# Another interleaving of two instruction streams in the woven block of a fused decoder kernel's second phase

### What does this kernel compute?

```python
x = _layernorm(x + _L0_attn_ref(x, ...))            # state-space mixer
x = _layernorm(x + _L0_xattn_ref(x, ctx_768, ...))
x = _layernorm(x + _L0_ffn_ref(x, ...))
x = _layernorm(x + _L1_attn_ref(x, ...))            # phase one ends inside this one
x = _layernorm(x + _L1_xattn_ref(x, ctx_768, ...))  # the "text" stage
x = _layernorm(x + _L1_ffn_ref(x, ...))             # the "mixture" stage
```

```python
def _L1_xattn_ref(x_text, x_vision, ...):
    scores = jnp.einsum('bthd,bghd->bhtg', Q, K) / np.sqrt(DH)
    topv, topi = jax.lax.top_k(scores, K_TOP)       # 32 of 154, 4 heads
    ...
    c_t = jnp.einsum('btg,bgd->btd', attn_mean, V)
    x = layernorm(x_text, g_norm_in, b_norm_in)
    x = x * (1.0 + mod_gate * scale_in) + mod_gate * shift_in
    y = s4d(x, ...)                                 # a product in frequency
    y = y * (1.0 + mod_gate * scale_out) + mod_gate * shift_out
    xt = x_text + y
    h = gelu(layernorm(xt, g_ffn, b_ffn) @ W1 + b1) @ W2 + b2
    return layernorm(xt + h, g_norm_out, b_norm_out)

def _L1_ffn_ref(x, ...):
    for j in range(2):
        gate = xf @ router_W[j] + router_b[j]
        weights = ...                               # softmax over the best 2 of 6 experts
        h = silu(h @ exp_Wg + exp_bg) * h           # per expert, h = xf @ exp_Wup + exp_bup
        combined = jnp.einsum('ne,enh->nh', weights, eo)
        ...                                         # 2 shared experts added
        xf = rmsnorm(xf + z) * norm_w[j]
    return xf
```

### Which lines change?

```diff
     "text": {
-        "tensor": ((0,2), (1,2), (0,5), (1,1), (0,1), (1,1), (0,3), (1,20), (0,1), (1,6), (0,1), (1,2), (0,1),
-            (1,2), (0,2), (1,1), (0,3), (1,2), (0,1), (1,2), (0,1), (1,2), (0,1), (1,4), (0,1), (1,2), (0,1), (1,5),
-            (0,1), (1,1), (0,1), (1,3), (0,1), (1,1), (0,1), (1,2), (0,1), (1,5), (0,1), (1,1), (0,1), (1,4), (0,1),
-            (1,1), (0,1), (1,1), (0,1), (1,1), (0,1), (1,1), (0,9)),
-        "scalar": ((0,2), (1,1), (0,5), (1,1), (0,1), (1,1), (0,2), (1,1), (0,1), (1,1), (0,3), (1,13), (0,1),
-            (1,1), (0,4), (1,1), (0,1), (1,1), (0,1), (1,1), (0,1), (1,5), (0,1), (1,3), (0,1), (1,1), (0,1), (1,1),
-            (0,1), (1,3), (0,1), (1,1), (0,1), (1,1), (0,1), (1,2), (0,1), (1,4), (0,1), (1,1), (0,1), (1,1), (0,2),
-            (1,1), (0,9)),
-        "vector": ((1,2), (0,5), (1,2), (0,5), (1,1), (0,4), (1,2), (0,1), (1,7), (0,1), (1,3), (0,1), (1,1), (0,7),
-            (1,2), (0,1), (1,1), (0,3), (1,2), (0,2), (1,1), (0,1), (1,1), (0,2), (1,1), (0,5), (1,1), (0,2), (1,1),
-            (0,3), (1,3), (0,1), (1,17), (0,2), (1,1), (0,1), (1,1), (0,4), (1,4), (0,3), (1,1), (0,1), (1,2),
-            (0,1), (1,3), (0,1), (1,1), (0,1), (1,1), (0,1), (1,1), (0,8)),
-        "gpsimd": ((0,1), (1,1), (0,15)),
-        "sync": ((1,1), (0,1)),
+        "tensor": ((0,2), (1,2), (0,2), (1,1), (0,2), (1,1), (0,2), (1,2), (0,1), (1,3), (0,2), (1,17), (0,1),
+            (1,2), (0,1), (1,2), (0,1), (1,3), (0,1), (1,1), (0,2), (1,1), (0,3), (1,1), (0,1), (1,1), (0,1), (1,1),
+            (0,1), (1,1), (0,1), (1,2), (0,3), (1,2), (0,1), (1,1), (0,1), (1,3), (0,1), (1,1), (0,1), (1,4), (0,2),
+            (1,4), (0,1), (1,6), (0,2), (1,3), (0,3), (1,1), (0,1), (1,1), (0,1), (1,2), (0,1), (1,1), (0,1), (1,2),
+            (0,1), (1,1)),
+        "scalar": ((0,2), (1,1), (0,2), (1,1), (0,3), (1,2), (0,1), (1,3), (0,1), (1,1), (0,1), (1,1), (0,1), (1,1),
+            (0,1), (1,3), (0,1), (1,2), (0,1), (1,2), (0,2), (1,2), (0,4), (1,1), (0,1), (1,1), (0,1), (1,1), (0,1),
+            (1,1), (0,1), (1,1), (0,2), (1,3), (0,2), (1,2), (0,2), (1,7), (0,2), (1,1), (0,1), (1,1), (0,1), (1,1),
+            (0,1), (1,1), (0,5), (1,3), (0,2), (1,2), (0,1), (1,1)),
+        "vector": ((1,2), (0,2), (1,1), (0,2), (1,1), (0,1), (1,3), (0,1), (1,4), (0,2), (1,2), (0,2), (1,1), (0,1),
+            (1,4), (0,4), (1,1), (0,5), (1,1), (0,4), (1,1), (0,1), (1,1), (0,5), (1,1), (0,2), (1,2), (0,5), (1,1),
+            (0,1), (1,1), (0,1), (1,1), (0,1), (1,2), (0,1), (1,1), (0,1), (1,1), (0,4), (1,4), (0,1), (1,1), (0,1),
+            (1,1), (0,1), (1,2), (0,1), (1,2), (0,1), (1,7), (0,3), (1,1), (0,2), (1,1), (0,1), (1,1), (0,2), (1,2),
+            (0,3), (1,1), (0,1), (1,1), (0,1), (1,1), (0,1), (1,3), (0,1), (1,1), (0,1), (1,2)),
+        "gpsimd": ((1,1), (0,16)),
+        "sync": ((0,1), (1,1)),
     },
```

### What does the profiler show before the change?

How to read it: one execution, slowest core, us unless ns; L and a number is a source line. 1 busy time by engine, 2 the same in 40 slices (tenths; PEclk the granted TensorE clock), 3 DMA queues, 4 the chain that set the end, 5 groups by cost and what they waited for, 6 DMA issues and landing times. The chain is left out here.

```text
span 1697.7 us, 22033 instructions
## 1 busy us (share of the span) xinstructions
PE 1234.7 (73%) x7208; PEld 704.8 (42%) x7208; DVE 1069.6 (63%) x3480; ACT 766.2 (45%) x1637; POOL 151.9 (9%) x214
## 2 busy tenths in 40 slices
PE   4668759478677687593677693666896888689687
PEld 3533436334354334361235462533553354345332
DVE  5555559575477655697792684727854875685544
ACT  4225349443377253492442693125333543434333
POOL 2213000031000130002000000200200020011000
PEclk8658969779789689697577796777897979788888
DMA  2010010100110100102000312000000000000000
GB/s 98 7 49 1 26 68 22 33 24 1 53 62 8 50 0 26 73 16 71 34 3 32 104 31 85 1 0 1 1 1 21 0 0 6 15 0 0 21 1 6
DMA packets 33855, 44.56 MB, mean 26 GB/s; under 512 B 13778, under 2 KB 24260, under 8 KB 32790
## 3 DMA queue, kind: packets, MB, share of 16 engines
q1 hardware_dynamic: 33750, 43.26, 7.6%
HBM read 34.90 MB, written 8.36 MB: 25 GB/s over the span
## 5 line engine op out<-in xcount | busy, mean ns | idle before, releaser
L1402 ACT ACTIVATE a_p<-a_p,a_mn 128x512 f32<-128x512 f32 x192 | 136.8, 715 | 46.7 <-DVE a_mn L1431 46.5
L1431 DVE CUSTOM_DVE_ANT_0 a_p<-ps,nbias 128x512 f32<-128x512 f32 x192 | 125.6, 684 | 45.8 <-PE ps L1355 45.4
L1363 PE MATMUL ps<-k_small,a_p 128*128 128x128 f32 x768 | 121.1, 282 | 3.9 <-DVE a_pt L1331 2.8
L1355 PE MATMUL ps<-a_ks,a_qs 72*128 72x512 bf16 x192 | 76.8, 413 | 48.8 <-DMA a_qs<-q_parts 48.8
L1363 PEld LDWEIGHTS ps<-k_small,a_p 128*128 128x128 f32 x768 | 93.6, 145 | 41.7 <-issue 16.8
L2334 DVE TENSOR_TENSOR e_h<-e_h,e_g 128x512 f32<-128x512 f32 x64 | 45.0, 703 | 101.4 <-ACT e_g L2250 101.2
L2242 ACT ACTIVATE e_h<-ps,k_cols 128x512 f32<-128x512 f32 x64 | 43.9, 686 | 125.0 <-PE ps L2156 121.0
L1331 DVE COPY a_pt<-ps 128x512 f32<-128x512 f32 x96 | 65.9, 687 | 3.5 <-PE ps L1363 3.5
L1927 POOL TENSOR_SCALAR c_dg<-k_small,c_r 128x128 f32<-128x128 f32 x48 | 29.1, 622 | 393.5 <-DVE c_r L2012 393.5
L2164 PE MATMUL ps<-e_h,k_f_g 128*128 128x512 f32 x96 | 53.2, 637 | 13.0 <-ACT e_g L2250 13.0
L938 PE MATMUL ps<-c_ks,c_qs 72*128 72x154 bf16 x192 | 29.9, 296 | 42.9 <-DMA c_qs<-cross_q_parts 40.2
(11 more groups left out here) (613 smaller groups left out, 3015.1 us busy)
## 6 DMA issues: line engine op xcount, KB each, us to landing
c_qs<-cross_q_parts SPq DMA_DIRECT2D x6, 576.0 KB
a_ks<-k_parts SPq DMA_DIRECT2D x36, 96.0 KB
a_qs<-q_parts SPq DMA_DIRECT2D x12, 288.0 KB
k_fwd<-in_fwd SPq DMA_DIRECT2D x1, 2048.0 KB, 8.7
k_inv<-in_inv SPq DMA_DIRECT2D x1, 2048.0 KB, 8.4
c_pt<-in_experts SPq DMA_DIRECT2D x6, 258.0 KB, 2.9
c_pt<-in_experts SPq DMA_DIRECT2D x6, 256.0 KB, 3.7
xin<-in_x SPq DMA_DIRECT2D x5, 256.0 KB, 5.7
```

Of the source, the lines that this page charges most:

```text
L1355: eng.matmul(ps[:, g, :], qs[:, HG * j + g, t * P:(t + 1) * P], ks[:, HG * j + g, :], start=True, stop=True).then_inc(s["sc"], 1)
L1363: mm = eng.transpose(ps[:, 4 + n % 3, k * P:(k + 1) * P], p[:, n % 8, k * P:(k + 1) * P], K["ident"])
L1402: eng.activation(p[:, n % 8, :], p[:, n % 8, :], ACT.Exp, bias=mn[:, n:n + 1], scale=-1.0, accum_out=rs[:, t, h:h + 1]).then_inc(s["p"], 1)
L1431: eng.tensor_tensor_reduce(p[:, n % 8, :], ps[:, g, :], K["nbias"][:, at:at + S], 1.0, 3.0e38, ALU.add, ALU.min, mn[:, n:n + 1]).then_inc( ...
```

### What were the times without the change?

| | us |
|---|---|
| median of 3 runs | 1703.86 (1697.99 to 1707.59) |
| the profiled execution, its own time | 1699.46 |
| its span in the trace | 1697.7 |
| PE busy over the span | 1234.7 (73%) |
| DVE busy | 1069.6 (63%) |
| ACT busy | 766.2 (45%) |
| POOL busy | 151.9 (9%) |
| mean granted TensorE clock | 0.809 of full speed |

### Faster or slower?

The edit saved 2.5% of the run time.

The changed kernel takes 1660.04 us (median of 4 runs, 1657.68 to 1662.53) against 1703.37 us before: a ratio of 0.9754, 95% interval 0.9729 to 0.9778.

A forecast was written before the change was run, and what follows sets the result against it. TensorE was taken as the fullest engine, with only its 30 idle us per pass movable. Terms of -5 + 2 = -3 us per pass, -9 over three, gave 1703.9 - 9 = 1695 us; 80% range 1676 to 1711 us.

The forecast's parts named there:

- Everything ahead of the end, counted as no net gain: In the middle, VectorE's gating product waits 23.4 us per pass for ScalarE, partly behind busy TensorE: no net gain counted.
- TensorE's 30 idle us per pass as all there is to win: TensorE, fullest at 120.7 of 151 us per pass: the change can only move the other 30 us.
- The end, 5 us saved: Last 38 us of a pass: text's feed-forward and norms among expert matmuls cut TensorE's 14.0 idle us, about 5 saved.
- The store, 2 us given back: End of a pass: the mixture's store moves behind the text strand's end, exposing 2.2 us before the next fetch.
- The way to the other side: Middle: finer alternation makes TensorE wait, 4 us more per pass than ends give; about 1712 us; over 0.5% slower: 0.20.
- no work is added: Whole pass: no work added or removed, so only TensorE's 30 us of waits and strand ends can move.

### Why was the prediction wrong, and what made the pass shorter?

A pass is one run of the woven block; it is told here in three parts. The start reaches to the end of the mixture's first hop (its first eight experts). The middle is the text's third and fourth tile of 128 tokens, each closed by a top-32 on VectorE, beside the routing and the experts of the mixture's second hop. The end is the text's convolution, which needs all four tiles, its feed-forward and its norms. Numbers are of the second pass where nothing else is said.

**The main cause.** The block weaves a long strand (the text stage, about 120 us when it runs alone, 1032.8 to 1153.1 us in the trace before) with a shorter one (the mixture stage, 86 us alone). In the old order the long strand's segments stood in in-order streams behind segments of the short one that waited, or that could have come later: its convolution started 112.5 us into the pass, and the pass took 153.6 us. In the new order it starts at 91.0 us and the pass takes 139.7 us. The three passes together take 416.7 us instead of 458.1, and that is where the whole gain lies. Two parts make it, of about equal size, and by different means:
- The start. With the new order in the start alone the kernel took 1681 us, where the kernel before took 1699 us beside it. Here the mixture's first experts are moved ahead on TensorE and ScalarE, so that their gates are ready when VectorE comes to them (its waits for them there fell from 5.7 to 0.4 us per pass), and the text's top-32 segments queued behind them run through sooner: the text strand is 7 us ahead when the convolution starts (105.2 instead of 112.5 us). Which engine's order does it was not separated.
- The middle together with the end. With these alone the kernel took 1682 us. Here the text is moved ahead: its third and fourth tile no longer stand behind the second hop's experts, and these experts are then left to stand between the text's serial last steps. Neither half gave anything by itself: with new start and middle and the old end, the three passes took 440.2 us, as with the new start alone (440.0); with the new end alone the kernel took 1718 us, 1.1% slower than before.

**Everything ahead of the end, counted as no net gain.** This is the step that failed. The forecast saw that VectorE's gating products wait 23.4 us per pass for ScalarE's gates, held that these waits lie partly behind a busy TensorE, and put nothing into its sum for the start and the middle. The runs showed some 18 us for the start alone, and 18 us for the middle with the end. In the middle, VectorE took 27.7 us from the third tile's factors to the fourth's, 10.4 of them waiting for gates of the second hop, while the fourth tile, ready to run, stood behind them; after the change it took 11.8 us. TensorE's busy time in that stretch before the change (us; busy us of TensorE's matmuls and weight loads, VectorE, ScalarE, GpSimd, with counts; granted clock; DMA share and GB/s):

```profile
1373.50:1401.20 27.70, 26.37 (x97) 15.68 (x98) 16.66 (x89) 13.44 (x29) 4.96 (x10) 0.78 0.00 0
```

TensorE was indeed busy, 26.4 of 27.7 us, but with experts that could have waited. The error was to take its busy time as well spent. With only VectorE's segments of the fourth tile moved ahead, the tile's factors came 19 us sooner and the kernel took the same time (ratio 1.0001), because TensorE's stream still had the same experts ahead of the text's matmuls. The orders of the engines have to be changed together.

**TensorE's 30 idle us per pass as all there is to win.** The forecast named TensorE as the fullest engine, took its busy time as fixed, and let the change move only the 30 us that it idles. Of these 8 were won (153.7 less 123.8 before, 140.0 less 118.0 after). The other 6 us of the shorter pass are TensorE's own busy time, a term that the sum did not have: the same 426 matmuls took 118.0 us at a mean granted clock of 0.88 of full speed, instead of 123.8 us at 0.84. What that is worth can be estimated from two passes of one kernel, with the same order and the same work, that were granted different clocks, as the second and the third of the one with new start and middle and the old end (same columns as above):

```profile
1301.60:1446.30 144.70, 117.82 (x426) 64.09 (x426) 100.19 (x462) 73.17 (x143) 13.58 (x27) 0.89 0.02 6
1446.30:1595.10 148.80, 122.08 (x426) 66.14 (x426) 99.97 (x462) 72.86 (x143) 13.98 (x28) 0.86 0.02 6
```

With 4.3 us more of TensorE's busy time the pass is 4.1 us longer. In three other changed kernels the same comparison gives 2.2 us of pass for 4.0 of busy time (the old order of the transfers in the new kernel), 2.7 for 2.2 (the new start alone) and 1.3 for 2.6 (all but the start). By these pairs, 3 to 7 us of the 13.9 may have come by way of the clock (an estimate). Only the order was changed, but no run held the clock, so how much of it follows from the order stays open.

**The end, 5 us saved.** The forecast took this as its main term: of 14 us that TensorE idles in the last 38 us of a pass, 5 would be filled by setting the text's feed-forward among expert matmuls. That is what the changed kernel does, and the idle time there fell to 10.7 us, by 3. What was missing is where the experts come from. At the old end hardly any is left, and with the new end alone the pass was 7 us longer (160.4 us); they must be put off from the middle. With them there, leaving the new end out costs 24 us over three passes (440.2 against 416.7 us), 8 per pass. So the term depends on the middle, which the forecast held to be worth nothing.

**The store, 2 us given back.** The forecast had the mixture's store exposed at the end of the pass, and this was right in kind and size: the next pass starts 3.7 us after the last write instead of 1.5, 2.2 us per pass. The other half of the same move, the fetch of the next sequence ahead of the store, was not priced: with the old order of the transfers the new kernel takes 1672.6 us instead of 1660.0.

**The way to the other side.** The forecast's strongest rival, that finer alternation costs 4 us more per pass than the ends give, would make 12 us over three passes and 1716 us; the 1712 us given for it does not follow from its own terms. It did not come about.

**More loads of ScalarE's tables.** The forecast said that no work is added. One kind is: in the second pass ScalarE loads a table 17 times instead of 8, and is busy 76.2 us instead of 65.2. Groups of instructions after the change, second pass (count | busy, mean ns | idle before):

```profile
L2250 ACT ACT_TABLE_LOAD x8 | 10.3, 1283 | 0.1
L249 ACT ACT_TABLE_LOAD x4 | 5.1, 1283 | 0.1
L1878 ACT ACT_TABLE_LOAD x3 | 3.8, 1283 | 0.1
L1906 ACT ACT_TABLE_LOAD x2 | 2.6, 1283 | 0.0
```

Nine loads more at 1283 ns are 11.5 us, and the pass is 14 us shorter all the same. That does not make them free. Over the whole pass ScalarE has 64 us to spare, but in 16 us of the text's feed-forward it is the fullest engine, 15.1 us busy with six loads (7.7 us), and VectorE waits for its gates there. The busy times of that stretch, and VectorE's waits in it:

```profile
1398.00:1414.00 16.00, 14.65 (x36) 5.49 (x35) 7.34 (x20) 15.12 (x19) 0.00 (x0) 1.00 0.00 0
```

```profile
DVE e_h L2334 <- ACT e_g L2250: 5.4, 2, 3.2
```

So some time may still be lost to them; no run took the loads away alone. The Trainium skill, "ScalarE: Activation LUTs", section "Table sets: the hidden batching unit", advises batching activations by set. Its section "What ACT_TABLE_LOAD costs" gives about 1283 ns for a load, with which the trace agrees, and 2.66 us for a whole switch, which would be 24 us for nine (an estimate by that page). Here the measurement differs and decides: a whole switch, from the end of one activation to the start of the next, takes 1.3 us (1399.65 to 1400.96), as the timeline after the change shows:

```profile
1398.96 0.69 ACT L2250 ACTIVATE e_g<-ps,k_cols 128x512 f32<-128x512 f32 x1 [0.22 <-PE ps L2164]
1399.66 1.28 ACT L249 ACT_TABLE_LOAD   x1
1400.96 0.30 ACT L249 ACTIVATE c_norm_h<-c_norm_mv,k_cols 128x4 f32<-128x4 f32 x1
```

### What carries over to other kernels?

When two independent strands share in-order streams, look for the places where the strand with the longer chain of dependences stands behind a segment of the other. If that segment waits for its input, feed it earlier, as in the start here. If it could as well come later, put it behind and keep it as filling for the long strand's serial steps, as in the middle and the end: a busy engine in the middle is no gain if it works on what could have filled the end. Judge an order by when the long strand passes each mark, in time from the start of the pass, and not by one engine's idle time in one stretch. Change the orders of the engines together, the transfers' too: VectorE's alone gave nothing (ratio 1.0001), and the new end's order alone made the kernel 1.1% slower.

### What did the runs show of the hardware?

That an engine works through its stream in order was seen in one run: with the fourth tile's factors 19 us earlier on VectorE, TensorE began the third tile's matmuls 83.7 us into the pass, 14 us behind the factors they need, as before (83.8), and the fourth tile's at 100.4 us (100.6). The Trainium skill says in "Trainium Architecture — The Big Picture", section "Inside one NeuronCore", that each engine has its own instruction stream and that they meet only through semaphores; the trace agrees, with VectorE ahead and TensorE unmoved. A switch of ScalarE's table took 1.3 us between two activations. Nine more of them per pass, 11.5 us of ScalarE's time, did not keep the pass from getting shorter, though ScalarE was busy 15.1 of 16 us where they stand closest.
